# Two PSUM banks instead of one for the attention and expert tiles of the first and the last batch

**Profile.** The page is one execution under the profiler, slowest core; times in us unless marked ns, Lnnn a source line. Parts: engine busy times, 40 slices in busy tenths (PEclk is TensorE's granted clock), DMA queues, the critical chain, the costliest instruction groups (busy, mean ns, idle before and its releaser), DMA issues.

```text
span 2260.9 us, 73067 instructions
## 1 busy us (share of the span) xinstructions
PE 2077.8 (92%) x24128; PEld 1806.0 (80%) x24128; DVE 1860.7 (82%) x6768; ACT 2024.0 (90%) x5937; POOL 1780.8 (79%) x1899
## 2 busy tenths in 40 slices
PE   4679999999999999999999999999999999999877
PEld 2568888888888888888888888888888888888755
DVE  4578888888888888888888888888888888888763
ACT  5689999999999999999999999999999999999862
POOL 2358888888888887888888888888888888777863
PEclk9789999999999999999999999999999999999987
DMA  4388778778877779767776887677788777789860
GB/s 142 114 191 175 159 156 172 162 170 188 172 157 154 175 157 175 183 162 169 163 173 156 182 185 164 165 169 169 161 176 187 159 168 165 169 152 183 172 129 15
DMA packets 711784, 367.16 MB, mean 162 GB/s; under 512 B 561392, under 2 KB 659952, under 8 KB 711408
## 3 DMA queue, kind: packets, MB, share of 16 engines
q1 hardware_dynamic: 711408, 362.50, 72.4%
HBM read 202.98 MB, written 25.17 MB: 101 GB/s over the span
## 4 chain that ended last, share of the span: by engine, by line
PE 61%; issue 11%; POOL 10%; ACT 8%; DMA 5%; DVE 5%; SPq 1%; ACTq 0%; DVEq 0%; POOLq 0%
PE ps_c_hidden L978 15%; PE ps_a_misc L978 14%; PE ps_c_out L978 14%; PE ps_b_misc L1115 5%; DMA b_probsT_hi_lo<-b_probs_hi_lo 5%; PE ps_b_scores L1101 3%; POOL bias L522 3%; PE ps_a_misc L1057 3%; ACT c_relu L684 2%; PE ps_a_scores L1038 2%; ACT ps_b_probs L658 2%; POOL ctxT_hi L488 2%; ACT a_qT_hi L603 1%; POOL a_qT_lo L480 1%; POOL ctxT_lo L491 1%
## 5 line engine op out<-in xcount | busy, mean ns | idle before, releaser
L522 POOL TENSOR_TENSOR bias<-bias,b_mask 128x512 f32<-128x512 f32 x512 | 645.0, 1274 | 6.2 <-DMA bias<-in_bias 5.8
L838 DVE CUSTOM_DVE_ANT_0 b_neg_scores<-ps_b_scores,bias 128x256 f32<-128x256 f32 x1024 | 391.2, 419 | 68.3 <-POOL bias L522 34.2
L845 DVE TENSOR_TENSOR b_probs_hi_lo<-ps_b_probs,b_probs_hi_lo 128x512 f16<-128x512 f32 x512 | 351.7, 687 | 107.3 <-ACT b_probs_hi_lo L666 104.9
L543 POOL TENSOR_TENSOR c_hidden_lo<-c_hidden,c_hidden_hi 128x512 f16<-128x512 f32 x288 | 335.1, 1163 | 48.4 <-issue 32.8
L978 PE MATMUL ps_c_hidden<-c_xT_hi,w_hi 128*128 128x256 f16 x1152 | 317.2, 275 | 19.9 <-ACT c_relu L684 19.9
L536 POOL TENSOR_TENSOR c_hidden<-c_relu 128x512 f32<-128x512 f32 x288 | 299.7, 1041 | 32.4 <-ACT c_relu L684 13.1
L978 PE MATMUL ps_c_out<-w_hi,c_hidden_hi 128*128 128x256 f16 x1152 | 315.6, 274 | 9.9 <-DVE acc L949 9.9
L978 PE MATMUL ps_c_hidden<-c_xT_hi,w_lo 128*128 128x256 f16 x1152 | 316.8, 275 | 0.0
L978 PE MATMUL ps_c_hidden<-c_xT_lo,w_hi 128*128 128x256 f16 x1152 | 316.7, 275 | 0.0
L978 PE MATMUL ps_c_out<-w_hi,c_hidden_lo 128*128 128x256 f16 x1152 | 315.9, 274 | 0.0
L978 PE MATMUL ps_c_out<-w_lo,c_hidden_hi 128*128 128x256 f16 x1152 | 315.8, 274 | 0.0
(11 more groups left out here) (194 smaller groups left out, 7491.0 us busy)
## 6 DMA issues: line engine op xcount, KB each, us to landing
bias<-in_bias SPq DMA_DIRECT2D x256, 512.0 KB, 4.2
q_stack<-qk_scratch SPq DMA_DIRECT2D x256, 64.0 KB, 2.5
x_ln<-in_x SPq DMA_DIRECT2D x32, 256.0 KB, 4.4
ctxT<-in_ctx SPq DMA_DIRECT2D x32, 256.0 KB, 4.4
x<-in_x SPq DMA_DIRECT2D x32, 256.0 KB, 5.5
qk_scratch<-b_qT_hi_lo SPq DMA_DIRECT2D x32, 256.0 KB, 4.5
qk_scratch<-b_kT_hi_lo SPq DMA_DIRECT2D x32, 256.0 KB, 3.7
k_stack_even<-qk_scratch SPq DMA_DIRECT2D x128, 64.0 KB, 2.5
```

The costliest lines, as they stand in the source:

```text
L522: gp.tensor_tensor(part, part, b_mask[:, :], ALU.add).then_inc(b_c_ok, 1)
L543: gp.tensor_tensor(c_hl[:, u, :], c_h[:, :], c_hh[:, u, :], ALU.subtract).then_inc(c_h_ok, 1)
L838: last = dve.tensor_tensor_reduce(out=b_t[:, u, c, :], in0=ps_bs[:, c * T:(c + 1) * T], in1=bias[:, slot, at:at + T], scale=-2.0, scalar=3 ...
L845: dve.tensor_tensor(b_p2[:, j % DEPTH, :, 1, :], ps_bp[:, :].rearrange("p (c t) -> p c t", c=CT), b_p2[:, j % DEPTH, :, 0, :], ALU.subtrac ...
```

**Starting point.**

- median of 3 runs: 2264.22 us (2259.8 to 2264.66)
- profiled execution: time, span: 2262.71 us, 2260.9 us
- TensorE, ScalarE, VectorE, GpSimd busy: 92%, 90%, 82%, 79%
- exponentials of a head of b (ScalarE, L656 and L658): 480 and 469 ns
- high part of b's probabilities (ScalarE, L666): 592 ns
- low part of b's probabilities (VectorE, L845): 687 ns
- bias, minimum of b's scores (VectorE, L838, two a head): 419 ns each
- relu of an expert (ScalarE, L684): 593 ns

**Computes.**

```python
x = x + attn(layernorm(x))            # q: 8 heads of 128, one k and v; causal softmax; Wo
x = x + xattn(layernorm(x), ctx)      # 16 heads of 16; scores + 2 * fside + attn_mask; softmax; Wo
x = x + ffn(layernorm(x))

def ffn(x):
    logits = einsum('btd,ed->bte', x, gate_w)
    idx = top_k(logits + lb_bias, 2)          # sigmoid weights of the two, normalised to sum 1
    hidden = square(relu(einsum('nd,ehd->neh', x, w1)))      # all 8 experts are computed
    moe = sum_e we[e] * (hidden[e] @ w2[e].T)
    return moe + square(relu(x @ cfc.T)) @ cproj.T
```

**Patch.** For batch 0 (`first`) and batch 31 (`final`) a tile's bank depends on the parity of its head or expert. Batch 0 borrows the banks of b and c for stage a; batch 31 borrows those of a for stages b and c, and b's score bank for c. The waits that guard a bank then look back two tiles instead of one. The other batches, the order of steps and the amount of work stay as they are.

```diff
+        def a_q_bank(b, r):
+            return ps_c1 if first(b) and r % 2 == 0 else ps_am
+        def a_s_bank(b, h):
+            return ps_bs if first(b) and h % 2 else ps_as
+        def a_pt_bank(b, h):
+            return ps_bp if first(b) and h % 2 else ps_apt
+        def a_pv_bank(b, h):
+            return (ps_c2 if h % 2 else ps_bm) if first(b) else ps_am
+        def b_s_bank(b, j):
+            return ps_as if final(b) and j % 2 else ps_bs
+        def b_p_bank(b, j):
+            return ps_apt if final(b) and j % 2 else ps_bp
+        def c_f1_bank(b, e):
+            return ps_am if final(b) and e % 2 else ps_c1
+        def c_f2_bank(b, e):
+            return ps_bs if final(b) and e % 2 == 0 else ps_c2
...
             def b_s(b, j):     # ScalarE
                 u = j % 2
                 act.wait_ge(b_t_ok, after(b, BH, j + 1))
-                act.wait_ge(b_p_ok, after(b, BH, j))
+                if final(b) and j == 1:
+                    act.wait_ge(a_pt_ok, BATCHES * AH)
+                act.wait_ge(b_p_ok, after(b, BH, max(j - 1, 0) if final(b) else j))
+                bank_p = b_p_bank(b, j)
...
             def a_qp(b, r):    # TensorE
-                if r == 0:
+                if first(b):
+                    if r == 0:
+                        pe.wait_ge(s_xl["a"], 1)
+                    elif r == 1:
+                        pe.wait_ge(a_vl_ok, 1)
+                    else:
+                        pe.wait_ge(a_q_ok, r - 1)
+                elif r == 0:
                     pe.wait_ge(a_vl_ok, after(b, 1, 1))
...
-                pe.wait_ge(a_t_ok, after(b, AH, h))
+                pe.wait_ge(a_t_ok, max(h - 1, 0) if first(b) else after(b, AH, h))
...
-                pe.wait_ge(a_pt_ok, after(b, AH, h))
+                pe.wait_ge(a_pt_ok, max(h - 1, 0) if first(b) else after(b, AH, h))
...
             def a_pv(b, h):
-                if h == 0:
+                if first(b):
+                    pe.wait_ge(a_o_ok, max(h - 1, 0))
+                elif h == 0:
                     pe.wait_ge(a_q_ok, after(b, 4, 4))
...
             def b_s(b, j):     # TensorE
-                pe.wait_ge(b_t_ok, after(b, BH, j))
+                if final(b) and j == 1:
+                    pe.wait_ge(a_t_ok, BATCHES * AH)
+                pe.wait_ge(b_t_ok, after(b, BH, max(j - 1, 0) if final(b) else j))
...
             def c_f1(b, e):
-                    pe.wait_ge(c_r_ok, after(b, NX, e))
+                    pe.wait_ge(c_r_ok, after(b, NX, e - 1 if final(b) else e))
...
             def c_f2(b, e):
-                if e == 0:
+                if final(b):
+                    if e == 1:
+                        pe.wait_ge(c_gd, BATCHES * GATE_STEPS)
+                    elif e > 1:
+                        pe.wait_ge(c_a_ok, after(b, NX, e - 1))
+                elif e == 0:
                     pe.wait_ge(c_gd, after(b, GATE_STEPS, GATE_STEPS))
                 else:
                     pe.wait_ge(c_a_ok, after(b, NX, e))
```

More of the change, by code:

```diff
@@ L294, in build, with first, final @@
         GATE_STEPS = 18
+        def first(b):
+            return isinstance(b, int) and b == 0
+        def final(b):
+            return isinstance(b, int) and b == BATCHES - 1
+        def a_q_bank(b, r):
[14 more added lines that the diff above has]
+            return ps_bs if final(b) and e % 2 == 0 else ps_c2
         pieces = [(n * STAGE, min(NW, (n + 1) * STAGE)) for n in range(N_PIECES)]
@@ L623, in a_pt @@
                 act.wait_ge(a_pv_ps, after(b, AH, h - 1))
-                act.activation(a_pTh[:, h % 2, :], ps_apt[:, 0:384], ACT.Copy).then_inc(a_pth_ok, 1)
+                act.activation(a_pTh[:, h % 2, :], a_pt_bank(b, h)[:, 0:384], ACT.Copy).then_inc(a_pth_ok, 1)
             def a_pv(b, h):
@@ L628, in a_pv @@
                 act.wait_ge(a_wo_ps, after(b, 1, 0))
-                act.activation(a_oh[:, h, :], ps_am[:, 0:T], ACT.Copy).then_inc(a_oh_ok, 1)
+                act.activation(a_oh[:, h, :], a_pv_bank(b, h)[:, 0:T], ACT.Copy).then_inc(a_oh_ok, 1)
             def b_kv(b, _):
@@ L652, in b_s @@
                 act.wait_ge(b_t_ok, after(b, BH, j + 1))
-                act.wait_ge(b_p_ok, after(b, BH, j))
+                if final(b) and j == 1:
+                    act.wait_ge(a_pt_ok, BATCHES * AH)
+                act.wait_ge(b_p_ok, after(b, BH, max(j - 1, 0) if final(b) else j))
+                bank_p = b_p_bank(b, j)
                 if j == 0:
                     act.wait_ge(b_i_ok, after(b, 1, 0))
-                act.activation(ps_bp[:, 0:T], b_t[:, u, 0, :], ACT.Exp, bias=b_mx[:, u, 0:1], scale=-1.0,
+                act.activation(bank_p[:, 0:T], b_t[:, u, 0, :], ACT.Exp, bias=b_mx[:, u, 0:1], scale=-1.0,
                                accum_out=b_sum[:, 0, j:j + 1])
-                act.activation(ps_bp[:, T:2 * T], b_t[:, u, 1, :], ACT.Exp, bias=b_mx[:, u, 1:2], scale=-1.0,
+                act.activation(bank_p[:, T:2 * T], b_t[:, u, 1, :], ACT.Exp, bias=b_mx[:, u, 1:2], scale=-1.0,
                                accum_out=b_sum[:, 1, j:j + 1]).then_inc(b_e_ok, 1)
@@ L665, in b_p_hi @@
                     act.wait_ge(b_pT_ok[free % RING], 16 * (free // RING + 1))
-                act.activation(b_p2[:, j % DEPTH, :, 0, :], ps_bp[:, :].rearrange("p (c t) -> p c t", c=CT),
+                act.activation(b_p2[:, j % DEPTH, :, 0, :], b_p_bank(b, j)[:, :].rearrange("p (c t) -> p c t", c=CT),
                                ACT.Copy).then_inc(b_ph_ok, 1)
@@ L683, in c_f1 @@
                 act.wait_ge(c_hh_ok, after(b, NX, e - 1))
-                act.activation(c_r[:, e % 2, :], ps_c1[:, :], ACT.Relu, scale=R_UP / W_UP).then_inc(c_r_ok, 1)
+                act.activation(c_r[:, e % 2, :], c_f1_bank(b, e)[:, :], ACT.Relu, scale=R_UP / W_UP).then_inc(c_r_ok, 1)
             def c_sq(b, e):
@@ L759, in a_pt @@
                 dve.wait_ge(a_pv_ps, after(b, AH, h - 1))
-                dve.tensor_tensor(a_pTl[:, h % 2, :], ps_apt[:, 0:384], a_pTh[:, h % 2, :],
+                dve.tensor_tensor(a_pTl[:, h % 2, :], a_pt_bank(b, h)[:, 0:384], a_pTh[:, h % 2, :],
                                   ALU.subtract).then_inc(a_pt_ok, 1)
@@ L766, in a_pv @@
                 dve.wait_ge(a_wo_ps, after(b, 1, 0))
-                dve.tensor_tensor(a_ol[:, h, :], ps_am[:, 0:T], a_oh[:, h, :], ALU.subtract).then_inc(a_o_ok, 1)
+                dve.tensor_tensor(a_ol[:, h, :], a_pv_bank(b, h)[:, 0:T], a_oh[:, h, :], ALU.subtract).then_inc(a_o_ok, 1)
             def a_qp(b, r):
@@ L773, in a_qp @@
                 for n in range(2):
-                    last = dve.scalar_tensor_tensor(out=a_q[:, r % 2, n, :], in0=ps_am[:, n * T:(n + 1) * T],
+                    last = dve.scalar_tensor_tensor(out=a_q[:, r % 2, n, :], in0=a_q_bank(b, r)[:, n * T:(n + 1) * T],
                                                     scalar=1.0 / W_UP, in1=pe_t, op0=ALU.mult, op1=ALU.add)
@@ L782, in a_s @@
                 carry_waits(dve)
-                dve.tensor_tensor_reduce(out=a_t[:, u, 0:128], in0=ps_as[:, 0:128], in1=tri[:, 128:256], scale=-A_SCALE,
+                dve.tensor_tensor_reduce(out=a_t[:, u, 0:128], in0=a_s_bank(b, h)[:, 0:128], in1=tri[:, 128:256], scale=-A_SCALE,
                                          scalar=3.0e38, op0=ALU.add, op1=ALU.min, accum_out=a_mx[:, u, 0:1])
-                dve.tensor_tensor_reduce(out=a_t[:, u, 128:384], in0=ps_as[:, 128:384], in1=tri, scale=-A_SCALE,
+                dve.tensor_tensor_reduce(out=a_t[:, u, 128:384], in0=a_s_bank(b, h)[:, 128:384], in1=tri, scale=-A_SCALE,
                                          scalar=3.0e38, op0=ALU.add, op1=ALU.min,
@@ L837, in b_s @@
                     at = (j % 2) * 512 + c * T
-                    last = dve.tensor_tensor_reduce(out=b_t[:, u, c, :], in0=ps_bs[:, c * T:(c + 1) * T],
+                    last = dve.tensor_tensor_reduce(out=b_t[:, u, c, :], in0=b_s_bank(b, j)[:, c * T:(c + 1) * T],
                                                     in1=bias[:, slot, at:at + T], scale=-2.0, scalar=3.0e38,
@@ L844, in b_p_lo @@
                 dve.wait_ge(b_ph_ok, after(b, BH, j + 1))
-                dve.tensor_tensor(b_p2[:, j % DEPTH, :, 1, :], ps_bp[:, :].rearrange("p (c t) -> p c t", c=CT),
+                dve.tensor_tensor(b_p2[:, j % DEPTH, :, 1, :], b_p_bank(b, j)[:, :].rearrange("p (c t) -> p c t", c=CT),
                                   b_p2[:, j % DEPTH, :, 0, :], ALU.subtract).then_inc(b_p_ok, 1)
@@ L940, in c_f2 @@
                     dve.wait_ge(s_out, after(b, 16, 0))
-                    dve.scalar_tensor_tensor(out=acc[:, :, :], in0=ps_c2[:, :].rearrange("p (c d) -> p c d", c=CT),
+                    dve.scalar_tensor_tensor(out=acc[:, :, :], in0=c_f2_bank(b, e)[:, :].rearrange("p (c d) -> p c d", c=CT),
                                              scalar=1.0 / (W_UP * H_UP), in1=x2[:, :, :], op0=ALU.mult,
@@ L948, in c_f2 @@
                 for c in range(CT):
```

(40 more changed lines are left out.)

**Predicted.** The prediction took only the two ends to matter, shifting the whole span one for one while the 30 middle batches keep their banks. Its terms, 3.5 + 3.5 + 4.7 = 11.7 us saved, gave 2252.5 us, range 2245 to 2259.

**Effect.** Run time went down by 0.77%.

The kernel took 2246.57 us (median of 8 runs) against 2263.36 us before (median of 8): the ratio is 0.9923, with a 95% interval from 0.9904 to 0.9942, or 13 to 22 us less. The profiled execution of after took 2250.18 us, the longest of its 8; its span is 12.5 us shorter than the span of before.

The account below looks back on a forecast made before the run.

Parts of the forecast that it names:

- the fill: Start of the kernel, batch 0: second banks shorten waits on single banks and their round trips, 3.5 us saved.
- the last expert stage: Batch 31's experts at the end: two banks take VectorE's accumulation and the relu off the path, 4.7 us saved together.
- the waits for the accumulation: Batch 31's last three expert tiles: each waits for a 0.89 us accumulation before its products; some 1.0 us each saved.
- the last cross attention: Batch 31's heads: the exponential stops waiting for the one probability bank, 0.27 us on 13 heads, 3.5 us saved.
- The attention outputs at the end: Output projection late in batch 0's attention, waiting for head tiles and weight pieces in turn: perhaps 1 us saved.
- The gaps for the relu: Batch 31's early expert tiles: they wait for a 0.6 us relu three times, 1.8 us saved.
- the slower case: Last experts: granted clock stays at 0.64 to the end, costing 18 us, about 2270 us; chance of slower 0.03.

**Why the prediction was right in direction and range, and too small.**

The forecast was 2252.5 us, 11.7 less, with a range of 2245 to 2259; measured were 2246.57 us, 16.8 less. Direction and range held, but two of the three terms were too small: the fill, and the last expert stage, where the waits for the accumulation were priced at twice what they brought and the rise of the clock was left out.

The main cause of the gain is that TensorE, and in the last cross attention ScalarE, no longer waits for a bank at the two ends of the program, where little other work fills the wait: about 5.2 us in the fill, 3.2 in the last cross attention and 6.5 in the last expert stage. Each is the mean of the profiles with these banks against the mean of those without: the residual behind cross attention of batch 0 is written at 160.0 instead of 165.2 us; the last batch takes 73.4 instead of 76.6 us from its attention's residual to the last head; the last expert stage takes 31.5 instead of 38.0 from its first group of expert products to the end. They add up to 14.9 us, inside the measured interval of 13 to 22. With batch 0's banks alone the kernel took 2255.59 us, and with batch 31's alone 2254.10, against 2262.07: 6.5 and 8.0 us, or 14.5 together. Whether the rest is more than scatter stays open.

**Fill, forecast 3.5 us, measured 5.2: mis-sized.** The round trips on single banks were the right mechanism: TensorE's waits for the readers of the attention-output bank (6.7 us in six) and of the score bank (3.7 us in three) are gone. The lead is kept through 30 unchanged batches, as the 6.5 us of batch 0's banks alone show. The clock does not explain the lead: from 20 to 160 us 0.82 was granted both before the change and with batch 0's banks alone. Which of the four kinds of tile brings how much was not separated. The forecast had 2 to 3 us before 40 us. At the start of the fifth weight piece's low part (44.3 us before) the lead was 1.4 us in the whole change, at a granted clock of 0.80 from 26 us to there, and 4.1 with batch 0's banks alone, at 1.00; without the second banks that start lay between 44.3 and 45.0 us, with the clock at 0.82 in one kernel and at 1.00 in others. From there to 60 us I had counted nothing, because VectorE and ScalarE are nearly full; the lead still grew by 0.8 us in both. The attention outputs at the end, put at 1 us, brought 1.5 and 1.3 (the last low part of an attention output comes at 65.1 and 62.7 instead of 68.8 us). At the residual behind attention the lead was 3.0 and 5.7 us, at the one behind cross attention 5.1 and 5.3. The stretch between these two residuals took 86.2 us in the whole change and 88.7 with batch 0's banks alone, against 86.1 to 88.6 in the four kernels without them, so no part of the gain is put down to it. Engines that are full over 20 us do not show that each of their instructions is free of waits.

**Last cross attention, forecast 3.5 us, measured 3.2: near.** The exponential waited for VectorE's 0.69 us read of the one probability bank 6.2 us in 12 waits, and no longer does. GpSimd keeps the gain small: it was already busy 9.86 of 10 us in the middle of the stage before the change, and is after it. The forecast named GpSimd's bias sums and the transposing DMAs for this; the chain of waits through the heads goes through the sums and also through the low part of an expert of the batch before, behind whose output products the next head waits, and no DMA stands in it up to 2196 us. The forecast's 0.27 us a head on 13 heads was 0.18 us on 15 steps (39.5 instead of 42.3 us). The forecast's two prices of a head, 2.54 and 2.25 us, are 0.29 apart and would have given 3.8 us, not 3.5.

**Last experts, forecast 4.7 us, measured 6.5: the parts were sized wrong, and the clock was left out.** The waits for the accumulation were to bring 3.0 us. With the output tiles' second bank alone the stage took 44.2 instead of 45.7 us, so they bring 1.5: at the end TensorE has only output groups of 1.3 to 1.5 us left, and the last of them wait for the square and the low part of their experts on GpSimd, which take 2.2. The gaps for the relu were to bring 1.8 us. With the hidden tiles' second bank alone it took 33.0 instead of 38.0 us from the first expert group on, 5.0 less. Three gaps of nearly 0.7 us are 2.0 of it; most of the rest, 2.9, is the clock: the first four groups took 10.5 us before, where now two at 2.4 to 2.6 and two at 1.3 take 7.6.

**The clock went the other way than the slower case feared.** That case had TensorE's granted clock stay low because its work is more broken up. The change makes the work less broken up: the expert products begin at half clock (0.50, or 1.2 GHz) in all six kernels, and the clock rises to 1.00 (2.4 GHz) behind the first two groups that follow one another without a gap. Where the relu is waited for, these are the third and fourth group, at 2.74 and 2.38 us; with the second hidden bank they are the first and second. Four slow groups stand in each of the three kernels without that bank, two in each of the three with it. With batch 0's banks alone, where the transposes just ahead of the stage ran at the quicker clock, there were four; with batch 31's alone, where they ran at half clock, two. So the shorter cross attention ahead and the clock's state ahead of the stage fall as causes, and chance is unlikely, with one profile of each kernel. The Trainium skill's page "TensorE: Matmul & The Clock Gate" (section "What's actually happening") tells that the clock is held at half by default and released by activity; the rows agree. Its section "A second HAM failure mode: psum-queue depth-cycling" tells that small idle times between groups of matmuls, as banks are cycled, can throw the clock back. No run here shows that: once the clock was up, it stayed at 0.99 from 2240 us to the end before the change, across gaps of 0.7 and 1.1 us. While it was at half, gaps of 0.7 us went with two more slow groups.

**What to carry to other kernels.**

At the ends of a software pipeline, where the other stages' engines and banks are idle, price each bank by its round trip (writer, reader, writer) and not by the busy shares. A gap in TensorE's work costs more than its length while the clock is at half, so count the slow groups behind it. When a wait is taken away, ask which wait ends next: here GpSimd's 2.2 us for an expert took back half of what the output tiles' second bank was to bring.

**What the runs showed that I had not expected.**

- Gaps of 0.7 us between groups of 2.7 us go with a granted clock of 0.50 five to ten microseconds into the last stage; without them it is 0.92 there and then 1.00.
- Runs of an unchanged middle differ: the residual behind cross attention of batch 30 came between 2147.7 and 2153.1 us in the four kernels whose first 31 batches are those of before. A part of 2 or 3 us is better read from its own stage than from the whole time.
- The first attention's lead differed at its end (last low part of an output at 65.1 us in the whole change, 62.7 with batch 0's banks alone, 68.8 before), and was the same at the residual behind cross attention (160.0 and 159.9). Why the two meet there stays open: the stretch between the two residuals of batch 0 also differs by 2.5 us among the four kernels that leave batch 0 as before.
